# An RWKV-6 decoder layer: order of the early loads, stacked Bp, and the order of the mixes around the scan

## The diff under test

The turn value moves from a transfer of its own into a twelfth column of `early`, and is read after the first mix matmul instead of before it. The five blocks of `Bp` are stacked by rows into two copies of 128 columns that lie in `proj`, at the rows at which the tanh of their group is now written in `hT`; the transfer `bp` and its memset go. `proj` keeps only what W, R and K need, 768 columns instead of 1058, and the rest becomes `gproj`, loaded behind `ints`. `xnat` is issued second, ahead of `early`, from a layout of one row for each partition. `Wr` is applied to `xT` and to `mixed` separately and summed in PSUM, as `Wk` was already, and both products of `xT` stand ahead of the W mix's. VectorE mixes R and K right after W, the centring of `Wv` comes behind them, and the G mix moves into the level loop; ScalarE's third tanh moves behind `kq0`; TensorE makes the miu of G and V between levels 1 and 2.

```diff
-EARLY, NEARLY = _offsets((("ident", P), ("shift", NS * SRC), ("A", NS * LR), ("cols", 11)))
-PROJ, NPROJ = _offsets((("tdA", C), ("tdB", C), ("WkT", C), ("WrT", C), ("WvT", C), ("Wg1", GR), ("Wg2a", C), ("Wg2b", C),
-                        ("hsel", NH)))
+EARLY, NEARLY = _offsets((("ident", P), ("shift", NS * SRC), ("A", NS * LR), ("cols", 12)))
+BLOCK = (0, 1, 1, 2, 2)
+COPY = (0, 0, 1, 0, 1)
+PROJ, NPROJ = _offsets((("bp", 2 * C), ("tdA", C), ("WkT", C), ("tdB", C), ("WrT", C)))
+GATE, NGATE = _offsets((("WvT", C), ("Wg1", GR), ("Wg2a", C), ("Wg2b", C), ("hsel", 16)))
...
+        turn = EA["cols"][0:1, 11:12].bitcast(I32)
         xnat = sb("xnat", [P, NK, C])
-        bp = sb("bp", [P, NS, C])
         proj = sb("proj", [P, NPROJ])
         W = {n: proj[:, o:o + w] for n, (o, w) in PROJ.items()}
+        bp = W["bp"].rearrange("p (t c) -> p t c", t=2)
+        gproj = sb("gproj", [P, NGATE])
+        W.update({n: gproj[:, o:o + w] for n, (o, w) in GATE.items()})
+        W["hsel"] = W["hsel"][:, 0:NH]
         ints = sb("ints", [P, NINTS], I32)
         lvl, mask_i = (ints[:, o:o + w] for o, w in INTS.values())
+        mask_i = mask_i[:, 0:MK]
         post = sb("post", [P, NPOST])
...
-        MIU = [bank[b][:, 0:S] for b in (0, 1, 7, 5, 0)]
+        MIU = [bank[b][:, 0:S] for b in (0, 1, 7, 5, 7)]
         MIXED = (W_, R_, K_, G_, V_)
-        HB = (7, 4, 2)
+        HB = (7, 2, 5)
...
             sp.dma_start(xmix[:], xmix_d).then_inc(d_xmix, 16)
+            sp.dma_start(xnat[:], x_d).then_inc(d_x, 16)
             sp.dma_start(early[:], early_d).then_inc(d_early, 16)
-            sp.dma_start(xnat[:], x_v).then_inc(d_x, 16)
             sp.dma_start(proj[:], proj_d).then_inc(d_proj, 16)
             sp.dma_start(ints[:], ints_d).then_inc(d_ints, 16)
+            sp.dma_start(gproj[:], gproj_d).then_inc(d_gate, 16)
             sp.dma_start(post[:], post_d).then_inc(d_post, 16)
             sp.dma_start(ctxT[:], ctxT_d).then_inc(d_ctx, 16)
             for k in range(EX // WCH):
...
         @block.gpsimd
         def _(pool):
             g = nc.gpsimd
-            pool.dma_start(turn[:], turn_d).then_inc(d_turn, 16)
...
-            g.memset(bp[:], 0.0).then_inc(init_p, 1)
             g.memset(hT[:], 0.0).then_inc(init_p, 1)
...
                 pool.wait_ge(ln_ve, n + 1)
                 g.tensor_tensor(rstd[:, t], ve[:, t], neghalf[:, t], ALU.pow).then_inc(ln_rstd, 1)
-            pool.wait_ge(init_p, 4)
+            pool.wait_ge(init_p, 3)
...
                 last.then_inc(h_done, 1)
             tanh_of(0)
             tanh_of(1)
             act.wait_ge(w1_pe, 1)
             a.activation(w1[:], bank[3][:, 0:S], ACT.Tanh).then_inc(w1_done, 1)
-            tanh_of(2)
             act.wait_ge(w2_pe, 1)
             a.activation(dec[:], bank[3][:, S:2 * S], ACT.Exp, bias=col["td_miu"]).then_inc(dec_done, 1)
...
             a.activation(kq0[:], kq[:], ACT.Copy).then_inc(kq0_done, 1)
+            tanh_of(2)
...
+            dve.wait_ge(d_x, 16)
+            for t in range(NK):
+                row_stats(LN_OWN + t, own(t))
             normed(0, LN_MIX, 1, mix)
-            dve.wait_ge(d_x, 16)
-            moments(LN_OWN, NK, own)
+            for t in range(NK):
+                mean_variance(LN_OWN + t)
+            with_eps(LN_OWN, NK)
             normed(1, LN_MIX + 1, MT - 1, lambda t: mix(1 + t))
...
             mix_in(W_)
-
-            dve.wait_ge(d_proj, 16)
+            mix_in(R_)
+            mix_in(K_)
+
+            dve.wait_ge(d_gate, 16)
...
             v.tensor_tensor(by_head(WvTc[:]), by_head(W["WvT"]), bc(wv_mean[:, 1, :], [C, NH, HD]), ALU.subtract).then_inc(wv_step, 1)
-            mix_in(R_)
-            add_own(R_)
-            mix_in(K_)
             dve.wait_ge(dec_done, 1)
             dve.wait_ge(k_pe, 1)
             v.scalar_tensor_tensor(kq[:], dec[:], 1.0, bank[6][:, 0:S], ALU.min, ALU.mult).then_inc(k_done, 1)
-            mix_in(G_)
...
                 if j == 0:
-                    add_own(G_)
                     own_products()
                 elif j == 1:
+                    mix_in(G_)
+                elif j == 2:
+                    add_own(G_)
                     mix_in(V_)
...
             pe.wait_ge(junk_done, 1)
             warm(16, 7)
-
-            pe.wait_ge(d_turn, 16)
-            turn0 = pe.value_load(turn[0:1, 0:1], min_val=0, max_val=NS - 1)
-            turns = [(turn0 + s * (B * S % NS)) % NS for s in ORDER]
             pe.wait_ge(d_early, 16)
-
             for k, slots in enumerate(SLOTS):
                 pe.wait_ge(ln_xn, k + 1)
                 t.transpose(bank[k][:, 0:P], xn[:, LN_MIX + k, :], ident)
                 c = slice(slots[0] * SRC, (slots[-1] + 1) * SRC)
                 t.matmul(bank[3 + k][:, 0:len(slots) * SRC], xn[:, LN_MIX + k, :], shift[:, c], start=True, stop=True).then_inc(mix_pe, 1)
+                if k == 0:
+                    turn0 = pe.value_load(turn, min_val=0, max_val=NS - 1)
+                    turns = [(turn0 + s * (B * S % NS)) % NS for s in ORDER]
...
             last.then_inc(own_pe, 1)
+            pe.wait_ge(mixT_done, MT)
             coefficients(1)
             coefficients(2)
             def miu(p):
-                t.matmul(MIU[p], bp[:, p, :], hT[:, p, bass.ds(turns[p], S)], start=True, stop=True).then_inc(miu_pe, 1)
-
-            pe.wait_ge(d_bp, 16)
-            pe.wait_ge(h_done, 1)
-            miu(W_)
+                t.matmul(MIU[p], bp[:, COPY[p], :], hT[:, p, bass.ds(turns[p], S)], start=True, stop=True).then_inc(miu_pe, 1)
+
             pe.wait_ge(own_done, 1)
             pe.wait_ge(d_proj, 16)
             t.matmul(bank[3][:, 0:S], W["tdA"], xT[:, 1:], start=True, stop=False)
+            pe.wait_ge(h_done, 1)
+            miu(W_)
+            t.matmul(bank[6][:, 0:S], W["WkT"], xT[:, 1:], start=True, stop=False)
+            t.matmul(bank[4][:, 0:S], W["WrT"], xT[:, 1:], start=True, stop=False)
             pe.wait_ge(mixed_done, W_ + 1)
             t.matmul(bank[3][:, 0:S], W["tdA"], mixed[:, W_], start=False, stop=True).then_inc(w1_pe, 1)
             pe.wait_ge(h_done, 2)
             miu(R_)
             miu(K_)
-            t.matmul(bank[6][:, 0:S], W["WkT"], xT[:, 1:], start=True, stop=False)
             pe.wait_ge(w1_done, 1)
             t.matmul(bank[3][:, S:2 * S], W["tdB"], w1[:], start=True, stop=True).then_inc(w2_pe, 1)
-            pe.wait_ge(x5_dve, 1)
-            t.matmul(bank[4][:, 0:S], W["WrT"], x5[:, R_], start=True, stop=True).then_inc(r_pe, 1)
+            pe.wait_ge(mixed_done, R_ + 1)
+            t.matmul(bank[4][:, 0:S], W["WrT"], mixed[:, R_], start=False, stop=True).then_inc(r_pe, 1)
             pe.wait_ge(mixed_done, K_ + 1)
             t.matmul(bank[6][:, 0:S], W["WkT"], mixed[:, K_], start=False, stop=True).then_inc(k_pe, 1)
-            pe.wait_ge(h_done, 3)
-            miu(G_)
...
             level(0)
+            level(1)
+            pe.wait_ge(h_done, 3)
+            miu(G_)
             miu(V_)
-            level(1)
-            pe.wait_ge(x5_dve, 2)
-            t.matmul(bank[7][:, 0:S], W["Wg1"][:, 0:P], x5[:, G_], start=True, stop=True)
             level(2)
             pe.wait_ge(wq_step, 3)
             t.matmul(bank[6][:, 0:C], W["wk"], wqc[:], start=True, stop=True).then_inc(mq_pe, 1)
+            level(3)
+            pe.wait_ge(x5_dve, 1)
+            t.matmul(bank[7][:, 0:S], W["Wg1"][:, 0:P], x5[:, G_], start=True, stop=True)
             t.matmul(bank[7][:, S:2 * S], W["Wg1"][:, GR - P:GR], x5[:, G_], start=True, stop=True).then_inc(g1_pe, 1)
-            level(3)
...
+    bp = np.zeros((P, 2 * C), np.float32)
+    for p, s in enumerate(ORDER):
+        bp[BLOCK[p] * LR:(BLOCK[p] + 1) * LR, COPY[p] * C:(COPY[p] + 1) * C] = g("L0_attn_Bp")[s]
     shared = {
-        "bp": g("L0_attn_Bp")[list(ORDER)].transpose(1, 0, 2),
         "proj": _packed(PROJ, NPROJ, {
-            "tdA": g("L0_attn_tdA"), "tdB": g("L0_attn_tdB"), "WkT": g("L0_attn_Wk").T, "WrT": g("L0_attn_Wr").T,
+            "bp": bp,
+            "tdA": g("L0_attn_tdA"), "tdB": g("L0_attn_tdB"), "WkT": g("L0_attn_Wk").T, "WrT": g("L0_attn_Wr").T}),
+        "gproj": _packed(GATE, NGATE, {
...
+        own_cols = np.concatenate([cols, np.zeros((P, 1), np.float32)], axis=1)
+        own_cols[0:1, -1:] = turns[:, 0:1].view(np.float32)
         cores.append({
-            "x_mix": x_mix, "turn": turns, "x": x[b], "ctxT": g("ctx_1024")[b].T,
-            "early": _packed(EARLY, NEARLY, {"ident": np.eye(P, dtype=np.float32), "shift": shift, "A": g("L0_attn_A"), "cols": cols})})
+            "x_mix": x_mix, "x": x[b].reshape(NK, P, C).transpose(1, 0, 2), "ctxT": g("ctx_1024")[b].T,
+            "early": _packed(EARLY, NEARLY, {"ident": np.eye(P, dtype=np.float32), "shift": shift, "A": g("L0_attn_A"), "cols": own_cols})})
```

(28 more changed lines are left out.)

## What the kernel has to compute

```python
# one decoder layer; x is 8 x 256 x 128, C = 128, two heads of 64
def attn(x, ...):                      # x is the layer norm of the layer's input
    x_last = concatenate([zeros_like(x[:, :1]), x[:, :-1]], axis=1)
    b_a = x_last - x
    xx = x + b_a * miu_x
    h = tanh(xx @ A).reshape(5, B * T, 32)     # 2048 x 160 read anew as 5 x 2048 x 32
    miu = einsum('smk,skc->smc', h, Bp).reshape(5, B, T, C) + lam
    x5 = x[None] + b_a[None] * miu
    w_in, k_in, v_in, r_in, g_in = x5
    w = td_miu + tanh(w_in @ tdA) @ tdB
    k = k_in @ Wk.T * exp(minimum(w, 0.0))
    v = v_in @ Wv.T
    r = r_in @ Wr.T
    g = tanh(g_in @ Wg1) @ Wg2
    y = wkv6(r, k, v, w, u)            # recurrence over the tokens
    return head_norm(y) * g @ Wo.T
x = x + attn(layernorm(x), ...)
x = x + cross_attention(layernorm(x), ctx, ...)
x = x + moe_ffn(layernorm(x), ...)     # 16 experts and a shared one
```

## The kernel as it stood

| | |
|---|---|
| time, median of 3 runs | 66.69 us |
| the profiled execution's own time | 67.12 us |
| its span, slowest core (all: 63.4 to 65.3) | 65.3 us |
| PE busy | 58.5 us (89%) |
| VectorE (DVE) busy | 46.4 us (71%) |
| ScalarE (ACT) busy | 34.8 us (53%) |
| GpSimd (POOL) busy | 27.8 us (43%) |
| issue of `xmix`, `early`, `xnat`, `proj` on the sync queue | 0.75, 1.18, 1.65, 2.11 us |
| granted TensorE clock of the eight cores | 0.999 to 1.0 |

### One profiled run, no edit

How to read it: one execution, slowest core, us unless ns; L and a number is a source line. 1 busy time by engine, 2 the same in 40 slices (tenths; PEclk the granted TensorE clock), 3 DMA queues, 4 the chain that set the end, 5 groups by cost and what they waited for, 6 DMA issues and landing times.

```text
span 65.3 us, 1313 instructions; the slowest of 8 cores (63.4 to 65.3 us)
## 1 busy us (share of the span) xinstructions
PE 58.5 (89%) x394; PEld 47.6 (73%) x394; DVE 46.4 (71%) x178; ACT 34.8 (53%) x106; POOL 27.8 (43%) x56
## 2 busy tenths in 40 slices
PE   4999169899888999999999997999999999999940
PEld 1335067586546997976479973999999999999930
DVE  4271498464899889299794577489999993958960
ACT  5200128879903999643799721179423938594300
POOL 3982040000674587359801943000000899986000
PEclk9999999999999999999999999999999999999999
DMA  0899899999994000000000000000000000000002
GB/s 0 235 172 248 241 329 312 333 336 308 339 358 178 25 0 10 5 0 0 0 5 0 0 0 10 0 0 0 0 0 0 0 5 10 0 0 0 0 0 80
DMA packets 2231, 5.78 MB, mean 88 GB/s; under 512 B 272, under 2 KB 912, under 8 KB 2224
## 3 DMA queue, kind: packets, MB, share of 16 engines
q1 hardware_dynamic: 2144, 5.61, 27.8%
q10 hardware_dynamic: 48, 0.08, 0.5%
q0 software_dynamic: 32, 0.00, 0.0%
HBM read 5.56 MB, written 0.13 MB: 87 GB/s over the span
## 4 chain that ended last, share of the span: by engine, by line
PE 76%; DMA 9%; DVE 6%; issue 3%; SPq 1%; ACT 0%; DVEq 0%
PE ps L1136 13%; DMA xnat<-in_x 9%; PE ps L968 6%; PE ps L1126 6%; PE ps L1125 5%; PE ps L1124 5%; PE ps L1093 5%; PE ps L898 3%; PE ps L1077 3%; PE ps L1085 3%; PE ps L1063 3%; PE ps L932 2%; PE ps L974 2%; PE ps L1051 1%; PE ps L1016 1%
## 5 line engine op out<-in xcount | busy, mean ns | idle before, releaser
L354 POOL TENSOR_TENSOR wl<-wffn,wh 128x256 fp32r<-128x256 f32 x15 | 10.5, 733 | 13.9 <-DVE r_tw L823 11.0
L1136 PE MATMUL ps<-wffn,aa 128*128 128x128 f32 x72 | 10.5, 276 | 0.0
L511 ACT ACTIVATE sg<-ps 128x256 f32<-128x256 f32 x16 | 5.9, 385 | 7.1 <-PE ps L1126 7.0
L1124 PE MATMUL ps<-xfh,wh 128*128 128x256 f32 x30 | 9.6, 319 | 0.0
L1136 PEld LDWEIGHTS ps<-wffn,aa 128*128 128x128 f32 x72 | 9.3, 192 | 0.2 <-DVE aa L844 0.2
L898 PE MATMUL ps<-junk 128*128 128x512 bf16 x25 | 7.8, 473 | 0.9 <-DVE junk L551 0.9
L1126 PE MATMUL ps<-xfh,wl 128*128 128x256 f32 x30 | 8.5, 285 | 0.0
L1125 PE MATMUL ps<-xfl,wh 128*128 128x256 f32 x30 | 8.5, 282 | 0.0
L844 DVE TENSOR_TENSOR aa<-sg,ps 128x256 f32<-128x256 f32 (+1 forms) x17 | 6.7, 399 | 1.4 <-PE ps L1136 0.7
L861 DVE SCALAR_TENSOR_TENSOR xtok<-ps,r_tw,xtok 128x128 f32<-128x128 f32 x20 | 6.1, 345 | 0.8 <-PE ps L1136 0.8
L898 PEld LDWEIGHTS ps<-junk 128*128 128x128 bf16 x25 | 2.9, 119 | 4.6 <-issue 2.5
(11 more groups left out here) (192 smaller groups left out, 128.6 us busy)
## 6 DMA issues: line engine op xcount, KB each, us to landing
wffn<-in_wffn SPq DMA_DIRECT2D x6, 576.0 KB, 11.8
proj<-in_proj SPq DMA_DIRECT2D x1, 529.0 KB, 8.1
post<-in_post SPq DMA_DIRECT2D x1, 352.0 KB, 9.2
early<-in_early SPq DMA_DIRECT2D x1, 279.5 KB, 3.1
ctxT<-in_ctxT SPq DMA_DIRECT2D x1, 256.0 KB, 9.6
xmix<-in_x_mix SPq DMA_DIRECT2D x1, 192.0 KB, 2.4
ints<-in_ints SPq DMA_DIRECT2D x1, 162.0 KB, 8.7
xnat<-in_x SPq DMA_DIRECT2D x1, 128.0 KB, 5.8
```

The lines of the kernel that those rows point to most:

```text
L354: g.tensor_tensor(wl[:, e - WHOLE], wffn[:, e, 0:2 * C], wh[:, e - WHOLE].bitcast(F32), ALU.subtract).then_inc(wl_done, 1)
L511: a.activation(sg[:, e % DEPTH, :], gate, ACT.Silu).then_inc(sg_done, 1)
L1124: t.matmul(dst, hi, xfh[:], start=True, stop=False)
L1136: last = t.matmul(y_at(e, h), aa[:, e % DEPTH, tile(h)], wffn[:, e, 2 * C:3 * C], start=e <= E, stop=e != E)
```

## On the chip

The kernel now needs 1.2% more time.

The changed kernel takes 67.37 us (median of 10 runs, 66.78 to 68.06), the kernel before in the same comparison 66.56 us (10 runs). The ratio is 1.012, with a 95% interval of 1.008 to 1.016: it is slower by 1.2%. Stages are read from the cores whose clock stayed at full speed, and core 2 of the profile serves for one thing only, the fall of the clock.

What follows compares the result with a forecast made beforehand. Bound up to level 0 by a chain of short steps beginning with a transfer, afterwards by TensorE's work, VectorE close behind; 2.6 us won minus 1.2 lost gives 66.69 - 1.4 = 65.3 us, range 64.4 to 66.4.

Steps and rivals of the forecast that it cites:

- The start: Ahead of the first miu: moving `xnat` behind `xmix` removes its wait, so the first miu starts near 9.5 instead of 11.42 us.
- From the first miu to level 0: Stretch before the scan: R addition, Wv centring and third tanh leave the path, two matmuls join; 5.3 us becomes 4.6.
- The loss in the levels: Scan levels: added G mix on VectorE and late miu products on TensorE make VectorE the bound, costing 1.2 us.
- The sum: Whole kernel: 2.6 us won by level 0 minus 1.2 us lost in the scan gives 1.4 us, passed through unchanged.
- The strongest way to the other side: Start: `early` or `proj` lands no earlier, 0.4 us won, 1.2 us still paid: 67.5 us; slower by over 1%: 0.07.

## Review

### Why the prediction was wrong

The prediction was 65.3 us (64.4 to 66.4), faster by 1.4 us; it came out slower by 1.2%, 67.37 us against 66.56 us. The main cause is that the gain forecast at the start, 1.9 us on the first miu product, did not come: that product started at 10.7 us in the median core, before at 10.6 us. Without it, the 0.6 us won between there and level 0 of the scan do not pay for the 0.7 us lost in the levels.

The slowdown itself has two parts, each shown by an experiment, while their sizes are rough:

- **Every core is longer.** At full clock a core takes 64.7 us on average instead of 64.3 us. Of these 0.4 us the stages account for 0.1 (0.7 lost, 0.6 won). The rest goes with the order of the loads: with `early` issued second again and all else kept, such a core takes 64.4 us, and the kernel 1.003 times the time of before (0.997 to 1.008).
- **On some cores TensorE's clock falls.** The change takes the miu product of G and the one of V out of TensorE's waits around kq, so that in 3 us there it is busy 1.75 us instead of 2.78; then in 8 of 72 cores, in 7 of 9 executions, the granted clock falls to 0.5 for some 3.4 us, which makes such a core 0.8 us longer on average. With junk matmuls in just these waits (busy 2.62 us), no core of 80 fell, the span at full clock stayed at 64.7 us, and the kernel took 1.003 times the time of before (0.999 to 1.007) instead of 1.012 (1.008 to 1.016). Directly, that is 67.04 us instead of 67.37 us, and the slowest core was shorter by 0.2 us on average. So the clock's share is about 0.3 us of the 0.8 us; the larger 0.9% between the two ratios rests on two comparisons, in which the kernel before took 66.56 and 66.96 us.

With the G and V work put back to its old places and the rest of the change kept, the falls went (0 of 80 cores) and the 0.7 us in the levels too, but with them the 0.6 us ahead of level 0; the kernel then took 1.000 times the time of before (0.996 to 1.004).

Point by point:

- **The start, 1.9 us forecast, nothing measured.** The step said that the move of `xnat` takes its wait away, and that the first miu starts near 9.5 instead of 11.4 us. It started at 10.7 us in the median core, before at 10.6 us. Two things failed. The 11.4 us were read on the slowest core of the profile, where `xnat` landed at 7.5 us; in the median core it had landed by 5.9 us, and on three cores the chain began with the junk matmuls and not with `xnat`. And `early`, pushed to the third place, landed at 6.4 to 7.6 us instead of 4.1 to 5.6 us, so that the first mix product of the median core started at 7.2 instead of 6.7 us. With `early` put back to second place, `xnat` was third again and landed at 5.5 to 7.2 us, and the first miu of the median core stood at 10.7 us. With everything behind `early` held back it landed at 6.0 to 6.5 us.
- **From the first miu to level 0, 5.3 to 4.6 us forecast: right.** It went from 5.29 to 4.69 us. But the two halves of the change need each other here: with the G and V work at its old places and the rest of the change kept, it is 5.32 us, as ScalarE's third tanh comes first; with the G and V order alone in the kernel before it is 5.22 us.
- **The loss in the levels, 1.2 us forecast: right in its direction, too large.** From level 0 to the scores of cross attention a core takes 15.42 us instead of 14.72 us, so the term measured 0.7 us. It belongs to the order of G and V: with that order alone put into the kernel before, it is 15.43 us. The forecast had put it down to VectorE. The chain shows another path, from kq through its copy and the third tanh on ScalarE to the miu products between levels 1 and 2, and VectorE only behind these.
- **What the prediction left out: the clock.** The prediction has no term for it: that work taken out of TensorE's waits lets the clock fall was put at nothing. The kernel before had a granted clock of 0.999 to 1.0 on all cores, and that was taken as given for any order of the work. On one core the clock fell after TensorE had stood idle 0.59, 0.41 and 0.26 us. "TensorE: Matmul & The Clock Gate" of the Trainium skill tells, in its section "A second HAM failure mode: psum-queue depth-cycling", of a kernel whose TensorE stands idle for short times between groups of matmuls, often enough that the clock goes down and up; that core agrees with it, while core 0 of the same execution, with nearly the same idle times, kept its clock.
- **The sum.** In the profiled executions, at full clock: start 0.1 us later, 0.6 us won ahead of level 0, 0.7 us lost in the levels, 0.2 us slower in all; 1.4 us faster had been forecast. The strongest way to the other side came out near the measured time, at 67.5 us, and in part by luck. It said that `early` lands late and that only 0.4 us are won ahead of level 0, and level 0 of the median core came at 15.4 instead of 15.9 us. But it paid 1.2 us in the levels where 0.7 was measured, and the clock, which was not in it, filled the difference. `proj`, which it also named, was not waited for.

Putting the turn value back into a transfer of its own, read ahead of the wait for `early`, gave 1.011 times the time of before: the read between the first two mix products costs 0.2 us there, and taking it out gains nothing. "DMA: Bandwidth & Descriptors" of the Trainium skill says, under "Issuing engines are not separate DMA queues", that transfers started by different engines share the same DMA engines; no run here separates that effect.

Open stays why a given core falls in one execution and not in the next, as cores with the same order and the same gaps did both. Also open is why the kernel before took 66.56 us beside the change and 66.96 us beside the variants.

### What to carry to other kernels

Before a wait at the start is put down as gain, read it on all cores: the slowest core of one profile is the one where the wait was longest, and a transfer moved forward pushes another back. Work that stands in TensorE's waits is not free to move; where it goes, the granted clock may fall in some cores of some executions. Filling the waits with junk matmuls is a cheap test of that, as here it left the busy times of the other engines as they were. Compare its result with the changed kernel directly, and see in how many executions a core with a lowered clock was the slowest, before the whole loss is put down to the clock.

### What the runs showed of the hardware that was not expected

- With TensorE busy 1.75 us in the 3 us around kq, and no idle time there over 0.6 us, a core fell to half clock in about one case in nine (8 of 72). With the waits filled (2.62 us), with the G and V work back (2.57 us) and in the kernel before (2.78 us) it was 0 of 80, 0 of 80 and 0 of 192. A fall made a core 0.8 us longer on average, and 1.02 to 1.08 us longer between kq and the scores on each of the seven fallen cores whose profiles were read.
- The 16 junk matmuls at the start of the kernel end at another time on every core, from about 6 to 7.5 us, so the first useful product can't come earlier than that on some cores whatever the loads do.
- `proj`, issued at 6.0 to 6.5 us instead of 2.1 us, landed at 9.3 to 11.0 us instead of 7.7 to 9.1 us and was waited for on seven of eight cores; the first miu of the median core started at 10.6 us all the same, as the first mix products had come 0.7 us earlier.
